# Routing from PSUM, gates on GpSimd, and a 512-column product for W2

## The chip, the cores and the metric

The kernel runs on one core of a Trainium2 chip. Its time is the device time of one execution in microseconds (us); several executions are made and their median is given. The engines are named as the profile names them: PE is TensorE (its weight loads have a row of their own, PEld), DVE is VectorE, ACT is ScalarE, POOL is GpSimd, and SP is the engine that issues most DMA.

## The reference

One transformer-like block on x of 4 x 1024 tokens with 256 features. Attention is a causal circular convolution with one softmaxed weight per position and head; the feed-forward part sends every token to 2 of 8 experts.

```python
xn = layernorm(x)                                   # no gain, no bias
# attention: 16 heads of 16 features
z   = softmax(einsum('bse,he->bsh', xn, W_A) * 0.25, axis=1)
out = conv_causal(z, xn @ W_V.T) @ W_O.T + b_O      # roll of z by i-j, masked to j <= i
# experts: H = 1024, K = 2
probs = softmax(xn @ router_w.T)
vals, idx = top_k(probs, 2)
for e in range(8):
    w = sum(where(idx == e, vals, 0), -1)           # the gate
    y = gelu(xn @ w1[e].T) @ w2[e].T
    ffn += w[:, None] * y
return x + out + ffn
```

## The kernel before

**The front.** 32 pieces of 128 tokens (NT) are normalised, turned by PE, and multiplied by `w_cat`, whose columns hold the 16 attention weights and the 8 router weights. The product stands with its outputs on partitions, so PE turns it back (`logits_turn(h)`, line 694) for each half h of the tokens; that leaves 16 x 32 numbers per partition in a PSUM bank, `ps_lg[0]` or `ps_lg[1]`, which later serve as banks for other things. Half 0 is copied to SBUF (`logits_z`) by ACT (line 601), half 1 by DVE (line 978). DVE then runs `top_two(h)` (lines 962 to 971), some ten small dependent steps, each waiting for the one ahead through one semaphore. From both halves it makes `mask` and its running count (lines 982 and 985), the softmax's sum and reciprocal (994, 995), and the gates `route_t`: mask times exponential (996), times reciprocal (997). After the gates it goes on to the experts' places (line 1002 on), hands `mixed_end` to POOL (line 1018), which makes the column labels (`labels()`, lines 489 to 502, twelve small steps), and builds one-hot matrices (1067, 1071, 1074) that PE multiplies in four blocks into the sorted list of tokens (line 734, among the value products of line 708). With the list (line 1089) POOL gathers the rows of the first tiles of 256 sorted tokens (line 424). The gathered rows hold their gates too: POOL wrote them into the table `xn_table` by eight DMAs (line 508), behind `labels()` in its program.

**The loop.** A tile is 256 sorted tokens of one expert (in tile 31, `MIX`, each half may have its own). The trace's run has 33 tiles. PE does, in this order: W1 (line 850, 48 products, or 96 narrow ones in `MIX`), with gelu on ACT (645, 646) giving f32 and a bf16 high half, and DVE making the low half (1157); in most tiles a convolution of two heads (760, 763) and an output projection (817, 826) of the attention; then W2 for the two halves m of the tile. W2 is kept as a bf16 high half (columns 0 to 255) and low half (columns 256 to 511) side by side in `w2s`. For each of 8 chunks c, three products of 256 columns are added up in one 256-column group: high gelu by low W2 (878), high by high (879), low by high (880). DVE multiplies the sum by the gate into `y` (1179), POOL adds it to `out` by an indirect DMA (457).

**What sets the order.** Every engine's order is written out by hand; semaphores alone tie them. DVE's part of a tile is `gelu_lo` four times, the attention's sums, the split of the rows of tile n+2, gates of n+2, the split of a weight piece (1111), then `y` of m = 0 and m = 1. `y` of tile n waits for the two scatters of tile n-1 (`acc_out`), W2 of tile n waits for `y` of tile n-1, same half.

The two reads of the turned logits and the three products of W2, as they stand:

```python
lg = lgz[:, ts, NH:NH + NE]
...
nc.tensor.matmul(ps_y[m], hi, w2s[:, half[m], c, D:2 * D], start=(c == 0), stop=False)
nc.tensor.matmul(ps_y[m], hi, w2s[:, half[m], c, 0:D], start=False, stop=False)
ins = nc.tensor.matmul(ps_y[m], lo, w2s[:, half[m], c, 0:D], start=False, stop=(c == KH - 1))
```

## Time and profile before

| | us |
|---|---|
| median of 3 runs (lowest, highest) | 517.14 (516.09, 517.25) |
| the profiled execution, whole | 515.92 |
| its span | 514.1 |
| PE busy | 497.0 (97%) |
| DVE, ACT, POOL busy | 267.1, 252.7, 240.9 |
| first W1 product of the loop starts | 68.92 |
| last product ends, about | 505.8 |
| granted clock of PE, mean | 0.994 |

The span is what the trace covers, from the first to the last record; the whole execution is 1.8 us longer. PE's busy share counts a pipelined product from its start to its modelled end, so that the starts, not the busy time, tell what a product costs. The chain of waits follows the end of the execution back to what released each step.

### The profile page before, as it was taken

To read this page: it belongs to the slowest core of one execution; us is meant where nothing else is said; L and a number is where in the kernel's file an instruction comes from. 1 tells how busy PE (TensorE), PEld (TensorE's weight loads), DVE (VectorE), ACT (ScalarE), POOL (GpSimd) and SP (SyncE) were. 2 spreads that over 40 slices of the span, in tenths; PEclk is the share of its full clock that TensorE was granted. 3 is DMA by queue.
4 is the path that set the end of the run, shared out by engine and by line. 5 is a ranking of instruction groups with operands and counts; after the bars stand their busy time and mean duration, and the time that the engine had idled before them with its cause. 6 is when DMAs were issued, how large, how long until landed. Compare 5 with 4: busy or idle time off the path is not lost.

```text
span 514.1 us, 13703 instructions
## 1 busy us (share of the span) xinstructions
PE 497.0 (97%) x4902; PEld 438.3 (85%) x4902; DVE 267.1 (52%) x567; ACT 252.7 (49%) x473; POOL 240.9 (47%) x205
## 2 busy tenths in 40 slices
PE   7999999999999999999999999999999999999993
PEld 6687789999899999999999999999999998888882
DVE  5799855444444555544555454444444455544331
ACT  3967664444344444555555555555544445544240
POOL 2807324444426354444545454545454454554552
PEclk9999999999999999999999999999999999999997
DMA  8995797999889898979798989998999865566654
GB/s 262 435 304 174 227 329 168 270 243 248 226 161 210 156 209 181 214 164 203 177 216 151 197 200 194 168 196 188 202 171 197 193 125 104 84 84 84 85 86 64
DMA packets 91601, 97.03 MB, mean 189 GB/s; under 512 B 40320, under 2 KB 70656, under 8 KB 91456
## 3 DMA queue, kind: packets, MB, share of 16 engines
q1 hardware_dynamic: 73840, 69.20, 52.9%
q0 software_dynamic: 17696, 26.91, 30.7%
q8 instruction: 47, 0.77, 0.6%
q14 instruction: 18, 0.15, 0.1%
HBM read 69.97 MB, written 22.19 MB: 179 GB/s over the span
## 4 chain that ended last, share of the span: by engine, by line
PE 86%; DVE 6%; DMA 2%; POOL 2%; issue 1%; ACT 1%; SPq 0%; POOLq 0%; DVEq 0%
PE bank L850 34%; PE bank L878 11%; PE bank L879 11%; PE bank L880 11%; PE bank L760 6%; PE bank L826 6%; PE bank L763 3%; PE bank L817 2%; DVE stats L905 1%; DMA x_normed<-x 1%; DMA x_sorted<-xn_table,list 1%; PE bank L708 1%; POOL out L457 1%; DVE onehot_v L1074 0%; DVE onehot_r L1067 0%
## 5 line engine op out<-in xcount | busy, mean ns | idle before, releaser
L850 PE MATMUL bank<-xT_split,w1s 128*128 128x256 bf16 (+1 forms) x1632 | 181.8, 270 | 0.9 <-issue 0.9
L645 ACT ACTIVATE gelu<-bank 128x512 f32<-128x512 f32 x132 | 78.8, 597 | 204.6 <-PE bank L850 203.9
L850 PEld LDWEIGHTS bank<-xT_split,w1s 128*128 x1632 | 156.4, 98 | 20.2 <-issue 1.4
L1157 DVE TENSOR_TENSOR gelu_lo<-gelu,gelu_hi 128x512 bf16<-128x512 f32 x132 | 91.6, 694 | 124.8 <-ACT gelu_hi L646 124.8
L424 POOL DMA_INDIRECT x_sorted<-xn_table,list x72 | 87.4, 1213 | 130.2 <-DVE gate L1132 106.5
L880 PE MATMUL bank<-w2s,gelu_lo 128*128 x528 | 143.9, 273 | 0.0
L879 PE MATMUL bank<-w2s,gelu_hi 128*128 x528 | 143.9, 273 | 0.0
L878 PE MATMUL bank<-w2s,gelu_hi 128*128 x528 | 143.9, 273 | 0.0
L457 POOL DMA_INDIRECT out<-y,list x66 | 107.2, 1625 | 60.3 <-DMA out<-attn_rows 29.4
L646 ACT ACTIVATE gelu_hi<-bank 128x512 bf16<-128x512 f32 x132 | 78.2, 592 | 0.0
L1179 DVE TENSOR_SCALAR y<-bank,gate 128x256 f32<-128x256 f32 x66 | 31.7, 481 | 65.5 <-PE bank L880 60.6
L879 PEld LDWEIGHTS bank<-w2s,gelu_hi 128*128 128x128 bf16 x528 | 51.6, 98 | 8.9
L878 PEld LDWEIGHTS bank<-w2s,gelu_hi 128*128 128x128 bf16 x528 | 51.7, 98 | 6.7 <-issue 0.3
L880 PEld LDWEIGHTS bank<-w2s,gelu_lo 128*128 128x128 bf16 x528 | 51.6, 98 | 6.0
L476 POOL DMA_DIRECT2D out<-attn_rows x16 | 20.8, 1302 | 50.1 <-DMA out<-y,list 47.3
L760 PE MATMUL bank<-v_split,toeplitz 128*128 128x256 bf16 (+7 forms) x384 | 41.4, 225 | 0.0
L763 PE MATMUL bank<-v_split,toeplitz 128*128 128x128 bf16 (+7 forms) x384 | 39.2, 195 | 0.0
L760 PEld LDWEIGHTS bank<-v_split,toeplitz 128*128 128x128 bf16 x384 | 32.9, 98 | 1.7 <-issue 0.6
L826 PE MATMUL bank<-w_o,attn_outT 128*128 128x256 f32 x128 | 34.1, 394 | 0.0
L763 PEld LDWEIGHTS bank<-v_split,toeplitz 128*128 128x128 bf16 x384 | 32.3, 97 | 0.2
L708 PE MATMUL bank<-w_v,xnT 128*128 128x256 f32 x128 | 31.0, 384 | 0.0
L708 PEld LDWEIGHTS bank<-w_v,xnT 128*128 128x128 f32 x128 | 23.7, 190 | 4.1 <-issue 0.4
(148 smaller groups left out, 464.5 us busy)
## 6 DMA issues: line engine op xcount, KB each, us to landing
toeplitz<-z_reversed SPq DMA_DIRECT2D x32, 1024.0 KB, 6.9
w_stage<-w1T SPq DMA_DIRECT2D x16, 512.0 KB, 5.0
w_stage<-w2T SPq DMA_DIRECT2D x16, 512.0 KB, 7.0
xn_table<-x_normed SPq DMA_DIRECT2D x8, 512.0 KB, 10.8
out<-attn_rows POOLq DMA_DIRECT2D x16, 256.0 KB
x_normed<-x SPq DMA_DIRECT2D x7, 512.0 KB, 8.1
x_sorted<-xn_table,list POOLq DMA_INDIRECT x72, 4.0
xT_split<-x_halves SPq DMA_TRANSPOSE x66
```

The costliest lines, as they stand in the source:

```text
L424: nc.gpsimd.indirect_dma_start(out=rows_of(n)[:, m, :], out_offset=None, in_=xn_dram[:, :], in_offset=bass.IndirectOffsetOnAxis(ap=idt[:, ...
L457: nc.gpsimd.indirect_dma_start(out=out[:, :], out_offset=bass.IndirectOffsetOnAxis(ap=idt[:, 2 * n + m:2 * n + m + 1], axis=0), in_=y[:, m ...
L645: nc.scalar.activation(act[:, q % 2, :], ps_h[q][:, :], ACT.Gelu)
L646: nc.scalar.activation(gh[:, 2 * q:2 * q + 2, :].rearrange("p c n -> p (c n)"), ps_h[q][:, :], ACT.Gelu).then_inc(gelu_done, 1)
L760: nc.tensor.matmul(ps_c[:, :, k:NJ, c], tz[:, j % 2, h, 0, t], v[:, :, HG * j + h, 0:NJ - k, :].rearrange("p l j d -> p l (j d)"), start=( ...
L763: ins = nc.tensor.matmul(ps_c[:, 0, k:NJ, c], tz[:, j % 2, h, 1, t], v[:, 0, HG * j + h, 0:NJ - k, :], start=False, stop=(k == NJ - 1), sk ...
L826: ins = nc.tensor.matmul(ps_o[o], aoT[:, o, c, :], wo[:, c, :], start=(c == 0), stop=(c == KD - 1))
L850: ins = nc.tensor.matmul(o[:, rows], w1s[:, half[m], wl, k, c * P:(c + 1) * P], xT[:, n % 2, xl, k, rows], start=(k == 0 and wl + xl == 0) ...
L878: nc.tensor.matmul(ps_y[m], hi, w2s[:, half[m], c, D:2 * D], start=(c == 0), stop=False)
L879: nc.tensor.matmul(ps_y[m], hi, w2s[:, half[m], c, 0:D], start=False, stop=False)
L880: ins = nc.tensor.matmul(ps_y[m], lo, w2s[:, half[m], c, 0:D], start=False, stop=(c == KH - 1))
L1157: nc.vector.tensor_tensor(gl[:, 2 * q:2 * q + 2, :].rearrange("p c n -> p (c n)"), act[:, q % 2, :], gh[:, 2 * q:2 * q + 2, :].rearrange(" ...
```

## The change

Three edits. **Routing**: the copy by ACT at line 601 and that by DVE at 978 are gone; `top_two(h)` waits for `lgt_done` and reads its logits in `ps_lg[h]`. `lgread_done` counts the halves that are read, and PE's `values(4)`, which writes into the bank of half 1, waits for two. **Gates**: the two multiplications of 996 and 997 go to POOL, ahead of `labels()`; the first waits for the mask and the exponential, the second for the reciprocal (`psum_done`). DVE goes from the reciprocal to line 1002's step. **W2**: the products of the high half of gelu by both halves of W2 are one product of 512 columns, whose low part stands in its own 256 columns of the bank; DVE multiplies that part by the gate into `y`, then adds the other part times the gate.

```diff
-        lgz = sb("logits_z", [P, NT, NP], F32, zone)
-        ps_y = [psz[:, 0, 0:D], psz[:, 1, 0:D]]
@@ POOL, ahead of labels()
+            pool.wait_ge(mask_done, 1)
+            pool.wait_ge(route_exp, 1)
+            step(nc.gpsimd.tensor_tensor(t8[:, :, :], both[:, :, :].rearrange("p e t -> p t e"), prob[:, :, :],
+                                         ALU.mult))
+            pool.wait_ge(psum_done, 1)
+            nc.gpsimd.tensor_tensor(t8[:, :, :], t8[:, :, :], c32[:, 3, :].unsqueeze(2).to_broadcast([P, NT, NE]),
+                                    ALU.mult).then_inc(gates_done, 1)
             labels()
             pool.wait_ge(gates_done, 1)
@@ ACT
-                if g == 7:
-
-                    a.wait_ge(lgt_done, 1)
-                    nc.scalar.activation(lgz[:, 0:NT // 2, :].rearrange("p t n -> p (t n)"), ps_lg[0][:, :],
-                                         ACT.Copy).then_inc(lgA_done, 1)
@@ PE, values(i)
-                    pe.wait_ge(lgB_done, 1)
+                    pe.wait_ge(lgread_done, 2)
@@ PE, W2
-                        nc.tensor.matmul(ps_y[m], hi, w2s[:, half[m], c, D:2 * D], start=(c == 0), stop=False)
-                        nc.tensor.matmul(ps_y[m], hi, w2s[:, half[m], c, 0:D], start=False, stop=False)
-                        ins = nc.tensor.matmul(ps_y[m], lo, w2s[:, half[m], c, 0:D], start=False, stop=(c == KH - 1))
+                        nc.tensor.matmul(psz[:, m, :], hi, w2s[:, half[m], c, :], start=(c == 0), stop=False,
+                                         skip_group_check=True)
+                        ins = nc.tensor.matmul(psz[:, m, 0:D], lo, w2s[:, half[m], c, 0:D], start=False,
+                                               stop=(c == KH - 1), skip_group_check=True)
@@ DVE, top_two(h)
-                lg = lgz[:, ts, NH:NH + NE]
+                v.wait_ge(lgt_done, h + 1)
+                lg = ps_lg[h][:, :].rearrange("p (t n) -> p t n", n=NP)[:, :, NH:NH + NE]
...
-                        step(nc.vector.scalar_tensor_tensor(t8[:, ts, :], oh[:, ts, 0, :], -BIG, lg, ALU.mult, ALU.add))
+                        nc.vector.scalar_tensor_tensor(t8[:, ts, :], oh[:, ts, 0, :], -BIG, lg, ALU.mult, ALU.add
+                                                       ).then_inc(lgread_done, 1)
+                        v.wait_ge(lgread_done, h + 1)
@@ DVE, after the mask
-            v.wait_ge(lgA_done, 1)
             top_two(0)
-            v.wait_ge(lgt_done, 2)
-            nc.vector.tensor_copy(lgz[:, NT // 2:NT, :].rearrange("p t n -> p (t n)"), ps_lg[1][:, :]).then_inc(lgB_done, 1)
-            v.wait_ge(lgB_done, 1)
             top_two(1)
...
-            step(nc.vector.reciprocal(c[3], c[2]))
-            step(nc.vector.tensor_tensor(t8[:, :, :], both_te, prob[:, :, :], ALU.mult))
-            nc.vector.tensor_tensor(t8[:, :, :], t8[:, :, :], wide(c[3]), ALU.mult).then_inc(gates_done, 1)
+            nc.vector.reciprocal(c[3], c[2]).then_inc(psum_done, 1)
@@ DVE, y
-                    nc.vector.tensor_scalar(y[:, m, :], ps_y[m], gate[:, n % 3, m:m + 1], None,
-                                            ALU.mult).then_inc(y_done, 1)
+                    nc.vector.tensor_scalar(y[:, m, :], psz[:, m, D:2 * D], gate[:, n % 3, m:m + 1], None,
+                                            ALU.mult).then_inc(ylo_done, 1)
+                    v.wait_ge(ylo_done, 2 * n + m + 1)
+                    nc.vector.scalar_tensor_tensor(y[:, m, :], psz[:, m, 0:D], gate[:, n % 3, m:m + 1], y[:, m, :],
+                                                   ALU.mult, ALU.add).then_inc(y_done, 1)
```

On DVE, around the end of `top_two(0)` and the start of `top_two(1)` (`logits_z` is the SBUF copy, `bank` is PSUM), before:

```order
94 L968 SCALAR_TENSOR_TENSOR onehot<-route_cnt,route_q_86 128x16x8
95 L978 COPY logits_z<-bank 128x512
96 L962 TENSOR_REDUCE cols_92<-logits_z 128x16
97 L963 TENSOR_TENSOR route_q_86<-logits_z,cols_92 128x128
98 L965 TENSOR_TENSOR prob<-logits_z,cols_92 128x128
```

and now:

```order
94 L972 SCALAR_TENSOR_TENSOR onehot<-route_cnt,route_q_85 128x16x8
95 L966 TENSOR_REDUCE cols_91<-bank 128x16
96 L967 TENSOR_TENSOR route_q_85<-bank,cols_91 128x128
97 L969 TENSOR_TENSOR prob<-bank,cols_91 128x128
```

The copy is out of the row, and the three steps behind it read the bank. On DVE from the softmax's sum to the experts' places, before:

```order
111 L994 TENSOR_REDUCE cols_92<-prob 128x32
112 L995 RECIPROCAL cols_92<-cols_92 128x32
113 L996 TENSOR_TENSOR route_t_84<-mask,prob 128x256
114 L997 TENSOR_TENSOR route_t_84<-route_t_84,cols_92 128x256
115 L1002 TENSOR_SCALAR per_expert_i<-bank 128x8
```

and now, with POOL's rows of the same place behind it (its DMA of line 420, the two multiplications, the first of `labels()`):

```order
110 L995 TENSOR_REDUCE cols_91<-prob 128x32
111 L996 RECIPROCAL cols_91<-cols_91 128x32
112 L1001 TENSOR_SCALAR per_expert_i<-bank 128x8
```

```order
15 L420 DMA out<-x 16x16384
16 L507 TENSOR_TENSOR route_t_83<-mask,prob 128x256
17 L510 TENSOR_TENSOR route_t_83<-route_t_83,cols_91 128x256
18 L489 TENSOR_TENSOR mixed_end<-mixed_end 128x1
```

The two multiplications left DVE and stand on POOL ahead of its first step for the labels. On PE, the first chunks of W2 of a tile before:

```order
251 L878 MATMUL bank<-w2s,gelu_hi 128x256
252 L879 REGISTER_ALU
253 L879 MATMUL bank<-w2s,gelu_hi 128x256
254 L880 MATMUL bank<-w2s,gelu_lo 128x256
255 L878 REGISTER_ALU
```

and now:

```order
251 L880 MATMUL bank<-w2s,gelu_hi 128x512
252 L882 MATMUL bank<-w2s,gelu_lo 128x256
253 L880 REGISTER_ALU
```

Two products and two weight loads stand where three and three stood, over the same 768 columns.

## Rows read from the trace of the kernel before

**Rows 1.** The page's first part: busy us, share, instructions of each engine

```profile
PE 497.0 (97%) x4902; PEld 438.3 (85%) x4902; DVE 267.1 (52%) x567; ACT 252.7 (49%) x473; POOL 240.9 (47%) x205
```

**Rows 2.** The waits: engine line <- releaser: us in total, times, longest

```profile
DVE cols L962 <- ACT logits_z L601: 2.4, 1, 2.4
PE bank L734 <- DVE onehot_v L1074: 2.2, 2, 1.1
DVE y L1179 <- DMA out<-y,list: 4.6, 2, 3.4
```

**Rows 3.** The chain that ended last, 26 to 75 us: start us, us, what

```profile
26.07 1.06 PE bank L708 x4
...
29.31 0.70 DVE logits_z L978
...
30.03 0.30 DVE cols L962
...
36.45 0.60 DVE route_t L996
...
37.07 0.42 DVE route_t L997
37.49 0.09 DVE per_expert_i L1002
...
44.94 1.17 POOL column_label L502
46.14 0.80 DVE onehot_a L1071
...
59.53 1.07 POOL x_sorted L424
...
68.92 5.41 PE bank L850 x48
```

**Rows 4.** Groups by shape, the front: busy us, mean ns, idle before

```profile
L409 POOL TENSOR_SCALAR x_normed<-x_normed,rstd,minus_mean_rstd 128x256 f32<-128x256 f32 x22 | 11.9, 552 | 9.3 <-DVE minus_mean_rstd L916 9.0
...
L947 DVE TENSOR_REDUCE z_stats<-bank 128x1 f32<-128x512 f32 x2 | 1.4, 678 | 0.0
...
L491 POOL TENSOR_TENSOR mixed_end<-mixed_end 128x1 f32<-128x1 f32 x1 | 1.0, 961 | 0.1
...
L1026 DVE TENSOR_REDUCE pos_f<-rank_of 128x64 f32<-128x512 f32 x1 | 0.7, 685 | 0.0
...
L492 POOL TENSOR_TENSOR mixed_end<-mixed_end 128x1 f32<-128x1 f32 x1 | 0.2, 193 | 0.1
```

**Rows 5.** By stretch: length, busy us of PE, PEld, DVE, ACT, POOL; PEclk, DMA, GB/s

```profile
43.00:44.00 1.00, 1.00 (x6) 0.90 (x5) 0.86 (x5) 0.85 (x2) 0.75 (x3) 1.00 0.00 0
```

**Rows 6.** The chain, 300 to 328 us, on PE in one tile

```profile
305.30 0.11 PE bank L878
...
310.54 5.24 PE bank L850 x48
```

**Rows 7.** Groups by shape, products on PE

```profile
L878 PE MATMUL bank<-w2s,gelu_hi 128*128 x528 | 143.9, 273 | 0.0
...
L718 PE MATMUL bank<-v_split,const_b 128*128 128x512 bf16 x12 | 4.5, 379 | 0.0
```

**Rows 8.** Groups by shape, the product by the gate on DVE

```profile
L1179 DVE TENSOR_SCALAR y<-bank,gate 128x256 f32<-128x256 f32 x66 | 31.7, 481 | 65.5 <-PE bank L880 60.6 <-DMA out<-y,list 4.6
```

**Rows 9.** Instructions in order of time on DVE, 284 to 326 us

```profile
298.42 0.88 DVE L1179 TENSOR_SCALAR y<-bank,gate 128x256 f32<-128x256 f32 x2 [3.44 <-DMA out<-y,list]
299.74 0.69 DVE L1157 TENSOR_TENSOR gelu_lo<-gelu,gelu_hi 128x512 bf16<-128x512 f32 x1 [0.45 <-ACT gelu_hi L646]
...
313.01 0.69 DVE L1157 TENSOR_TENSOR gelu_lo<-gelu,gelu_hi 128x512 bf16<-128x512 f32 x1 [1.94 <-ACT gelu_hi L646]
```

**Rows 10.** Instructions in order of time, the last two of the trace

```profile
505.82 0.48 DVE L1179 TENSOR_SCALAR y<-bank,gate 128x256 f32<-128x256 f32 x1 [2.14 <-PE bank L880]
506.58 1.57 POOL L457 DMA_INDIRECT out<-y,list  x1 [1.01 <-DVE y L1179]
```

More of the change, by code:

```diff
@@ L217, in build @@
         x0_in, = sems("x0_in")
+        ylo_done, = sems("ylo_done")
+        psum_done, = sems("psum_done")
         xT_in = sems("xT_in0 xT_in1")
@@ L221, in build @@
             "consts_done zpad_done stats_done aggr_done std_done rstd_done coef_done xn_done xnp_done")
-        tp_done, evac_done, lg_done, lgT_done, lgt_done, lgA_done, lgB_done, whi_done, wlo_done = sems(
-            "tp_done evac_done lg_done lgT_done lgt_done lgA_done lgB_done whi_done wlo_done")
+        tp_done, evac_done, lg_done, lgT_done, lgt_done, lgread_done, whi_done, wlo_done = sems(
+            "tp_done evac_done lg_done lgT_done lgt_done lgread_done whi_done wlo_done")
         vmm_done, vhi_done, vneg_done, vlo_done = sems("vmm_done vhi_done vneg_done vlo_done")
@@ L970, in top_two @@
                     if i == 0:
-                        step(nc.vector.scalar_tensor_tensor(t8[:, ts, :], oh[:, ts, 0, :], -BIG, lg, ALU.mult, ALU.add))
+                        nc.vector.scalar_tensor_tensor(t8[:, ts, :], oh[:, ts, 0, :], -BIG, lg, ALU.mult, ALU.add
+                                                       ).then_inc(lgread_done, 1)
+                        v.wait_ge(lgread_done, h + 1)
                         left = t8[:, ts, :]
             z_max(0, 0, NJ // 2)
-            v.wait_ge(lgA_done, 1)
             top_two(0)
-            v.wait_ge(lgt_done, 2)
-            nc.vector.tensor_copy(lgz[:, NT // 2:NT, :].rearrange("p t n -> p (t n)"), ps_lg[1][:, :]).then_inc(lgB_done, 1)
-            v.wait_ge(lgB_done, 1)
             top_two(1)
-            both_te = both[:, :, :].rearrange("p e t -> p t e")
             step(nc.vector.tensor_tensor(both[:, :, :], oh[:, :, 0, :].rearrange("p t e -> p e t"),
```

## The prediction, made before the kernel was run

> **What bounds the kernel now.** I read the profile in this order: the busy shares, the waits, the chain, then time-ordered rows of single places.
>
> PE is busy for 497.0 of 514.1 us [rows 1], so no other engine can set the end for long. But a busy PE is not a useful one at each place. The chain of the front [rows 3] shows it: from the last turned logits, 29.31 us, to the gather of the first sorted rows, 59.53, it runs over DVE, and for the labels over POOL. PE fills this time with the value products, and waits for DVE's one-hots now and then (2.2 us in two waits [rows 2]). Behind the gather come the DMA, the turn and W1 of tile 0 at 68.92 [rows 3]. From there on the list of waits has nothing of weight on PE, and the chain is PE's own work, tile after tile, 13.26 us for most of them. So there are three places with three prices. A microsecond off DVE's chain in the front moves the whole loop up by one, as long as PE and DMA of the front can follow. In the loop only PE's own time counts. Behind the last product everything counts that stands between it and the last scatter [rows 10].
>
> **Routing.** The copy of half 1 starts at 29.31 and what follows it at 30.03 [rows 3]: 0.72 us of the chain, gone. What the steps of `top_two` cost from PSUM in place of SBUF is the next question. No row shows these very steps on a bank; the nearest are two reductions of 512 numbers, 678 ns from a bank and 685 ns from SBUF [rows 4]. I take no difference. The bound is 0.05 us either way for each of the four reading steps of half 1, so 0.2 us.
>
> ACT's copy of half 0 held DVE for 2.4 us in all [rows 2], of which some 1.2 us go with the copy; but DVE, then early, waits for half 1 instead, and that comes from PE. ACT is free 0.6 us sooner for turning the last tokens, yet the chain goes into that product from PE's own line 708 [rows 3] and not from ACT: I put 0.1 us down to it, bounds 0 and 0.3. The new wait, `values(4)` for half 1 being read, comes after the sixth step of `top_two(1)`, near 31.2 us. PE reaches that product more than three us later, behind three rounds of value products. It costs nothing.
>
> **Gates.** DVE loses two steps, from 36.45 to line 1002's step, which the trace has at 37.41 (its share of the chain begins at 37.49) [rows 3]: 0.96 us. On POOL the two multiplications have no row. The nearest is one of the same 256 numbers with scalars, 552 ns [rows 4]; with two tensors, one of them read across, I take 0.8 us each, bounds 0.5 and 2. They hide: the first can run from 33.9, when the mask is ready, the second from 35.6 to 36.4, and `labels()` is released at 40.2 less the gain, 38.4. The cover is 2 us; only a multiplication of over 2.8 us would cost. The eight DMAs of the gates stand behind `labels()` as before and move with it.
>
> One thing may bite: POOL's tiny step of line 491 took 961 ns where its like at 492 took 193 [rows 4], and in time it lay under DVE's 1.06 us step with two SBUF inputs. The Trainium skill (SBUF — State Buffer, Who interferes with whom) says the two share a port pair, and that a DVE instruction with two SBUF inputs contends with a GpSimd instruction that reads SBUF. By that rule the second multiplication would hold up DVE's first step of the kind, line 1008's; the trace agrees for POOL as the one held. From line 491's row one such hold is 0.77 us at most; the second multiplication should be over when DVE comes to 1008, 0.8 us behind line 1002. I take 0, bound 0.4.
>
> **What follows in the front.** Sum of the chain: 0.72 + 0.1 + 0.96 = 1.78, say 1.8 us. Can the rest follow? DVE's one-hots need the table's writes landed. They would start near 43.0 in place of 44.85, and between 43 and 44 the DMA already moved nothing [rows 5]; so it just does. PE idled 2.2 us waiting for the one-hots [rows 2], so it can come earlier by at most that before it is itself what is late: 1.8 fits, with 0.4 to spare. The weights, toeplitz loads and the gather are issued from the same chain and move as a block. Line 502's step, 1.17 us of the chain though it handles one number, lies under DVE's one-hot and ends with it; the two shift together. I take 1.8 us, bounds 0.9 (POOL holds DVE once, bank reads cost 0.2, PE's or DMA's share late by 0.3) and 2.2.
>
> **W2.** One tile's W2 and its next W1: the first product of W2 starts at 305.30, W1 at 310.54 [rows 6]. 48 products of 256 columns in 5.24 us are 109.2 ns each. The column's own time comes from the durations: 273 ns for 256 columns, 379 ns for 512 [rows 7], 106 ns for 256 more. So about 2.5 ns of the 109.2 are a charge for each product, whatever its width. The columns stay (768 a chunk), the weight loads run beside the products, and the register step that falls away is the sequencer's, which is ahead. 528 products fewer at 2.5 ns are 1.3 us. Bounds: 0, if the charge is one of columns, and 1.7 (109.2 less 106, 3.2 ns).
>
> TensorE: Matmul & The Clock Gate of the Trainium skill (Wait — 56ns, not 53.3ns?) gives the same fixed charge, about 2.5 ns. The page's section Back-to-back issue gap also states 131 ns a product for a stream of 512-column ones with their loads.
>
> **y.** Each half has one more pass on DVE. The multiplication from a bank takes 481 ns [rows 8]; the added pass has the same size and a gate too, so 0.48 and some 0.03 us between dependent steps: 0.51 us. DVE has room: after `y` of m = 1 it sits idle for 1.94 us before the next `gelu_lo` [rows 9]. That row stands for nearly all tiles. W2 needs the bank of `y` a tile later. Where `y` waited 3.44 us for a scatter and both halves came together at 298.42, `gelu_lo` followed at 299.74 [rows 9]; there it comes 0.7 us late, and W2, at 305.3, does not notice. At the end nothing hides it: `y` at 505.82, the scatter at 506.58 [rows 10]. Plus 0.51 us, bounds 0.4 and 0.7.
>
> **Sum.** -1.8 - 1.3 + 0.5 = -2.6 us. The profiled execution would go from 515.92 to 513.3. The median of the runs lies 1.2 us above it; I apply the difference to the median: 517.14 - 2.6 = **514.5**.
>
> **The rivals.**
> *The front is bound by something else* (PE, ACT's copies among the value products, or a DMA). For it: PE has 0.4 us in hand, the table's writes about as much. Against: most transfers are released by the same chain. The front then gives 0.6 in place of 1.8, and the sum is -1.4: 515.7.
> *The charge is not saved.* If the 2.5 ns go with columns, W2 gives 0 and the sum is -1.3: 515.8. Against: the durations of rows 7.
> *The wide products overlap further.* If consecutive wide products ran into one another, so that the second 256 columns cost next to nothing, each of the 528 pairs would lose up to its 109.2 ns: 58 us, 459. The durations of rows 7 speak against it: 106 ns more for 256 columns more. Chance 0.01. By the skill's 131 ns, above, it would be 46 us and 471.
> *Slower: the scatter chain.* `y` is done 0.5 us later, the scatters wait for it and for each other, the next `y` waits for them, and DVE is blocked in order ahead of `gelu_lo`. Price and point: in the tile of 298.42 `y` may come about 3 us later yet before PE waits for `gelu_lo`; past that every microsecond is one of PE. Waits of this kind are two in the trace, 3.4 us the longest [rows 2]. If the scatters lost 0.5 us a tile over ten tiles and PE paid for 5 us, the sum would be +2.4: 519.5. POOL and its DMA have some 4 us of slack in two tiles, so I give it 0.06.
>
> **How the numbers follow.** Forecast (within 1 us of 514.5) 0.60; front otherwise bound 0.17; charge not saved 0.16; wide overlap 0.01; scatter chain 0.06. A difference under 0.3%, 1.55 us, is about what a measurement of this kernel can't tell from none. The forecast lies beyond it at 2.6; I count 0.58 of its 0.60 as faster and 0.02 as same, of the next two (-1.4, -1.3) 0.11 as faster and 0.22 as same, the wide overlap as faster. Faster 0.70, same 0.24, slower 0.06. The range: bounds of the terms, -2.2 - 1.7 + 0.4 = -3.5 and -0.9 - 0 + 0.7 = -0.2, so 513.6 to 516.9, and the low end taken 0.9 lower, since single runs of before already reach 1.05 below their median. 512.7 to 516.9.
>
> **What would show it.** In the profile after: no idle time of DVE on ACT ahead of `top_two(0)` but one on PE ahead of `top_two(1)`; the step from reciprocal to places without a gap; POOL's two multiplications over before 38; one-hots starting near 43, W1 of tile 0 near 67.1; W2's 32 products in 5.20 us; `y` as two rows of 0.48, and 0.7 us from the last product's end to 1.3. It would be wrong if W1 of tile 0 stays near 68, if W2 keeps 5.24, or if PE waits for `gelu_lo` anywhere in the loop.

## The result, and the profile after

The changed kernel took 511.47 us in the median of 4 runs (510.85 to 512.57), the kernel before beside it 517.19 (516.09 to 517.66). The ratio is 0.9888, with a 95% interval of 0.9873 to 0.9903: 5.7 us, where 2.6 were forecast. Three more comparisons gave 0.9900 [0.9879, 0.9921], 0.9930 [0.9905, 0.9956] and 0.9902 [0.9881, 0.9923]. The faster side was right; the size was off by a factor of two, and the time lies below the range.

The profiled executions are 515.92 and 511.47 us, 4.45 apart. So 1.3 us of the difference of the medians isn't between these two traces.

The first part of the page of the changed kernel answers to [rows 1]: busy us, share, instructions.

```profile
PE 492.0 (97%) x4341; PEld 385.8 (76%) x4374; DVE 296.9 (58%) x630; ACT 252.2 (49%) x472; POOL 242.5 (48%) x207
```

PE is 5.0 us less busy, but 33 of its 528 wide products have no record in this trace (a later trace of the changed kernel, `after_again`, has all of them and 493.6 us), so this number is rough. DVE is 30 us busier, by the second pass of `y`, and that costs nothing in the loop. The waits (engine line <- releaser: us in total, times, longest) answer to [rows 2]:

```profile
DVE cols L966 <- PE bank L696: 2.6, 2, 1.3
...
DVE y L1178 <- DMA out<-y,list: 1.5, 2, 1.0
...
PE bank L736 <- DVE onehot_v L1073: 0.9, 1, 0.9
```

The first: DVE waits for PE's turned logits and no longer for ACT's copy, as forecast. The last: PE's wait for the one-hots fell from 2.2 to 0.9 us, so a good part of the slack that the prediction counted on is used up. The chain of the front, against [rows 3]:

```profile
25.30 1.06 PE bank L710 x4
...
27.99 0.45 PE bank L696 x4
28.54 0.30 DVE cols L966
...
34.56 0.35 DVE cols L996
35.18 0.55 DVE per_expert L1003
...
42.67 1.18 POOL column_label L502
43.87 0.80 DVE onehot_a L1070
...
57.25 1.07 POOL x_sorted L424
...
64.03 0.66 PE bank L748 x4
66.49 5.41 PE bank L852 x48
```

Between the last turned logits and `cols` there is no step any more. This execution also started its value products 0.77 us earlier (25.30 in place of 26.07), ahead of everything that the change touches. From the first value product, the 1.06 us row, to the first gather it is 31.95 us against 33.46, 1.51 less. (The chain counts that product 0.07 us late; by its own start, used from here on, the two are 32.02 and 33.53.) W1 of tile 0 is 2.43 us earlier in all, 1.66 without that head start.

On DVE, in order of time, the place where the gates' steps stood, and below it POOL's two multiplications:

```profile
34.56 0.35 DVE L996 RECIPROCAL cols<-cols 128x32 f32<-128x32 f32 x1
34.83 0.10 DVE L1001 TENSOR_SCALAR per_expert_i<-bank 128x8 int32<-128x8 f32 x1
...
35.18 0.53 DVE L1003 CAST per_expert<-per_expert_i 128x8 f32<-128x8 int32 x1
```

```profile
33.33 0.85 POOL L507 TENSOR_TENSOR route_t<-mask,prob 128x256 f32<-128x256 bf16 x1 [9.68 <-DVE mask_prefix L986]
35.06 0.63 POOL L510 TENSOR_TENSOR route_t<-route_t,cols 128x256 f32<-128x256 f32 x1 [0.88 <-DVE cols L996]
```

The multiplications take 0.85 and 0.63 us, for 0.8 each forecast. The cast of 8 numbers takes 0.53 us and ends just behind POOL's second multiplication; with nothing of POOL beside it, it takes 0.17 (the run `gate_late`, below).

In the loop, groups by shape (busy us, mean ns; the wide product's with 495 of its 528 records):

```profile
L880 PE MATMUL bank<-w2s,gelu_hi 128*128 x495 | 163.0, 379 | 0.0
L882 PE MATMUL bank<-w2s,gelu_lo 128*128 x528 | 143.9, 273 | 1.9 <-issue 0.2
```

The wide product has the 379 ns of [rows 7], and a chunk of 768 columns takes 0.325 us where three products took 0.327. A full tile goes from 13.26 to 13.22 us. From W1 of tile 0 to W1 of the mixed tile, the one with two experts, it is 411.75 us before and 410.5 after: 1.25 us for 31 tiles, which is the forecast charge.

The rest is around the mixed tile. These are PE's rows before, between its last product of W2 and W1 of the last tile:

```profile
493.97 0.27 PE L880 MATMUL bank<-w2s,gelu_lo 128*128 x1
494.95 0.72 PE L850 MATMUL bank<-xT_split,w1s 128*128 128x256 bf16 x5 [0.71 <-issue]
```

and after:

```profile
489.84 0.27 PE L882 MATMUL bank<-w2s,gelu_lo 128*128 x1
489.95 0.71 PE L852 MATMUL bank<-xT_split,w1s 128*128 128x256 bf16 x5
```

Products follow each other by 0.11 us; before there were 0.98. Ahead of the last tile PE's sequencer loads the number of used tiles (line 311), compares and branches (314) and loads the expert's number (830, now 832). The rows of one line in the trace (ns; at what time), of before and of after:

```profile
L311 PEldq TENSOR_LOAD <-tile_place x1: 303/303/303, 493.0 to 493.0; - x1
L830 PEldq TENSOR_LOAD <-tile_place x1: 569/569/569, 493.8 to 493.8; - x1
```

```profile
L311 PEldq TENSOR_LOAD <-tile_place x1: 297/297/297, 487.8 to 487.8; - x1
L832 PEldq TENSOR_LOAD <-tile_place x1: 428/428/428, 488.6 to 488.6; - x1
```

From the first load to the next tile's W1 the sequencer needs 1.92 us before (493.03 to 494.95). It came to this place 1.1 us before PE was ready for that W1, so PE had to wait; after, it came 2.15 us before, and PE didn't. This was in no term of the sum, and the experiments are mostly about it.

### The profile page after: what moved, and what is told of

It reads as the page before. It is cut to its first block, busy times and chain, and to the rows that moved or that the text cites. A ratio compares the mean times of both kernels' runs of the same rounds, so it can differ in the third digit from the quotient of the medians.

```text
span 509.7 us, 12408 instructions
## 1 busy us (share of the span) xinstructions
PE 492.0 (97%) x4341; PEld 385.8 (76%) x4374; DVE 296.9 (58%) x630; ACT 252.2 (49%) x472; POOL 242.5 (48%) x207
## 4 chain that ended last, share of the span: by engine, by line
PE 77%; DMA 9%; DVE 6%; POOL 2%; issue 2%; ACT 1%; SPq 0%; POOLq 0%; DVEq 0%
PE bank L852 30%; PE bank L880 18%; PE bank L882 11%; PE bank L762 6%; PE bank L828 5%; DMA out<-y,list 4%; PE bank L765 3%; DMA out<-attn_rows 3%; PE bank L819 1%; DVE stats L908 1%; POOL out L457 1%; DMA x_sorted<-xn_table,list 1%; DMA x_normed<-x 1%; PE bank L710 1%; DVE onehot_v L1073 0%
## 5 line engine op out<-in xcount | busy, mean ns | idle before, releaser
L880 PE MATMUL bank<-w2s,gelu_hi 128*128 x495 | 163.0, 379 | 0.0
L880 PEld LDWEIGHTS bank<-w2s,gelu_hi 128*128 128x128 bf16 x528 | 51.5, 98 | 59.1 <-issue 0.6
L1181 DVE SCALAR_TENSOR_TENSOR y<-bank,gate,y 128x256 f32<-128x256 f32 x66 | 31.9, 484 | 2.4
L1140 DVE TENSOR_TENSOR attn_rows<-bank,b_o 128x256 f32<-128x256 f32 x32 | 13.4, 422 | 23.7 <-PE bank L828 19.8
```

Source lines behind the costliest of these rows:

```text
L880: nc.tensor.matmul(psz[:, m, :], hi, w2s[:, half[m], c, :], start=(c == 0), stop=False, skip_group_check=True)
```

## The experiments

PE's sequencer is the part that goes through the program, loads registers, branches, and hands the products over to PE; how far it is ahead of PE is called its lead here. Theory A: PE's sequencer runs ahead of PE by a number of products, not by a time. Wider products are more time ahead, and hide what the sequencer does in between. Rival B: the parts are not additive. Rival C: the gap closed for another reason. All times of one comparison are from one chip; "the span W1 to W2" is from W1 of tile 0 to the start of the last product of W2, 436.59 us before and 433.98 after in the first traces.

### Each part alone

`routing_only` has this, and no copies (an extract):

```
-                lg = lgz[:, ts, NH:NH + NE]
+                v.wait_ge(lgt_done, h + 1)
+                lg = ps_lg[h][:, :].rearrange("p (t n) -> p t n", n=NP)[:, :, NH:NH + NE]
```

> The kernel before with the routing's part alone: top_two reads the turned logits in PSUM, both copies are gone. By the accounting of the two traces (theory A) this is 0.72 us of the copy and about 0.1 us of ACT: W1 of tile 0 comes 0.8 us earlier, measured from the start of the front's chain, the time is 0.6 to 1.0 us shorter, and the gap of about 0.9 us between the mixed tile's last W2 product and the last tile's first W1 product stays. The rival (theory B: the effects of the parts are not additive, the front gains only when both parts come together) would give 0 to 0.3 us here.

Ratio 0.9980 [0.9970, 0.9989], 515.49 against 516.41 us: 0.9 us. From the first value product to the first gather 0.68 us less. The gap stays.

`gates_only` moves the two multiplications to POOL (the first is shown):

```
-            step(nc.vector.tensor_tensor(t8[:, :, :], both_te, prob[:, :, :], ALU.mult))
-            nc.vector.tensor_tensor(t8[:, :, :], t8[:, :, :], wide(c[3]), ALU.mult).then_inc(gates_done, 1)
+            step(nc.gpsimd.tensor_tensor(t8[:, :, :], both[:, :, :].rearrange("p e t -> p t e"), prob[:, :, :],
+                                         ALU.mult))
```

> The kernel before with the gates' part alone: GpSimd multiplies both * prob and by the reciprocal, DVE stops behind the reciprocal. Theory A: DVE loses 0.96 us between the reciprocal and the first step of the places; the multiplications on POOL take 0.85 and 0.65 us, and the second holds one of DVE's casts for about 0.35 us, so W1 of tile 0 comes 0.6 to 0.9 us earlier and the time falls by as much. The gap of 0.9 us behind the mixed tile stays. Rival: if POOL's hold of DVE is more than one cast here, 0.2 us or less remains.

Ratio 0.9985 [0.9975, 0.9994], 0.65 us. The front is 0.73 us shorter to the first gather, with the same cast of 0.53 us in it.

`w2_only` has the product of 512 columns and the two passes of `y` (an extract):

```
-                        nc.tensor.matmul(ps_y[m], hi, w2s[:, half[m], c, D:2 * D], start=(c == 0), stop=False)
-                        nc.tensor.matmul(ps_y[m], hi, w2s[:, half[m], c, 0:D], start=False, stop=False)
+                        nc.tensor.matmul(psz[:, m, :], hi, w2s[:, half[m], c, :], start=(c == 0), stop=False,
+                                         skip_group_check=True)
```

> The kernel before with W2's part alone: products of 512 columns for gelu's high half and y in two passes. Theory A (PE's sequencer runs ahead by a number of instructions; fewer and wider products are more time ahead, which hides the branch and the register loads ahead of the last tile): loop -1.3, the gap of 0.9 us ahead of the last tile closes and the mixed tile is 1.3 us shorter in all, tail +0.5 to +0.7, so 1.9 to 2.3 us shorter, and the trace has no gap at the mixed tile's end. Rival C (the gap closed because the front or a transfer moved, not because of the products' width): the gap of 0.9 us is still there, and the time is 0.7 us shorter. Together with the other two single parts, theory A's sum is 3.5 to 4.2 us; if the three sum to 5.7 as the medians do, something in the runs' medians is real that the one pair of traces doesn't show.

Ratio 0.9947 [0.9928, 0.9966], 514.01 us: 2.4 us. The gap is gone and the span W1 to W2 433.76, 2.8 less than before; the tail, from the last product's start to the last scatter's, grew from 1.07 to 1.59. So rival C falls: W2's edit alone closes the gap, with the front as before.

`front_only` has routing and gates, and W2 as before.

> Routing and gates together, W2 and y as before. Theory A: 1.5 us in the front (first value product to first gather 32.0 in place of 33.5), nothing else; the gap of 0.9 behind the mixed tile stays; time 1.3 to 1.6 us shorter, the sum of the two single parts. Rival B (the parts are worth more together): over 2.2 us.

Ratio 0.9958 [0.9943, 0.9972]: 2.3 us, more than the 1.57 of the two medians alone. But the trace has 32.03 us from the first value product to the first gather where before has 33.53, so 1.5 us, beside 0.68 + 0.73 = 1.41 for the two parts; the span W1 to W2 is 436.78, as before. By its median this run has what rival B expected (over 2.2 us). The intervals of the three ratios are wide enough for both readings (2.3 us has 1.4 to 2.9). I take it that the parts add up, since the traces say so; the runs' times don't decide. The medians of the three single parts add up to 4.0 us.

### Is it the sequencer?

`no_branch` is the kernel before, with the load of the number of tiles, the comparison and the branch ahead of the last tile left out on PE alone:

```
-            for_tiles(pe, tile)
+            for_tiles(pe, tile, sure=MAYBE + 1)
```

> The kernel before, but PE runs the last tile, which this data always uses, without the comparison and the branch ahead of it; the other engines keep theirs. Nothing else is changed. Theory A (the gap of 0.9 us ahead of the last tile is PE's sequencer, which loads the count of tiles, compares and branches and then loads the expert's number, and is less time ahead than these take): the gap shrinks to 0.3 us or nothing, and the time falls by 0.6 to 1.0 us. Rival C (the gap is something that the last tile's products wait for, a transfer or a weight): it stays at 0.9 us and the time does not move.

The last product of W2 starts at 494.09 and W1 at 494.20: no gap, and the span W1 to W2 is 436.08. The time, however, moved by 0.2 us only (ratio 0.9995 [0.9981, 1.0009]), which neither shows the 0.6 to 1.0 us expected nor excludes them. The trace bears theory A out, the times don't decide.

`mix_narrow` is the changed kernel, with three products of 256 columns in the mixed tile alone (an extract):

```
-                        nc.tensor.matmul(psz[:, m, :], hi, w2s[:, half[m], c, :], start=(c == 0), stop=False,
+                        if n == MIX:
+                            nc.tensor.matmul(psz[:, m, D:2 * D], hi, w2s[:, half[m], c, D:2 * D], start=(c == 0),
```

> The changed kernel, but in the mixed tile alone, the last one before the branch, gelu's high half has two products of 256 columns again in place of one of 512. The same columns, 16 products more. Theory A (the sequencer's lead is a number of instructions): the gap of some 0.9 us between the mixed tile's last W2 product and the last tile's first W1 product is back, the time is 0.8 to 1.3 us longer than the changed kernel's. Rival C (the gap came from something else): no gap, and 16 x 2.5 ns = 0.04 us longer, which is none.

PE, in order of time:

```profile
490.78 0.27 PE L888 MATMUL bank<-w2s,gelu_lo 128*128 x1
491.81 0.83 PE L852 MATMUL bank<-xT_split,w1s 128*128 128x256 bf16 x6 [0.76 <-issue]
```

The gap of 0.9 us is back, with every other tile wide. So it is the width of the products just ahead of the branch. What the width does there is not quite theory A's fixed number. Counted in PE's rows, the load of line 311 starts with 8 or 9 products not yet begun where the mixed tile's W2 is narrow (in all seven such traces in which it stands there), and with 13 where it is wide (in all nine): the mixed tile's own W1 has used the lead up (next section), and over W2 the sequencer gets further ahead of wide products than of narrow ones.

The time expected, 0.8 to 1.3 us longer, did not come: 512.30 us beside 512.12, with four runs each and intervals of 1 us to either side, so that 0.9 us isn't excluded. One thing that can take the gain shows at the end of the trace of `after_again`, the changed kernel on the same chip.

> The changed kernel, unaltered, as the yardstick of this call: 4.5 us (theory A, what the two traces account for, with 0.8 us in it that the traces had by chance at the start of the front) to 5.7 us (the first medians) shorter than before. Theory A says 3.7 to 4.5 for the median of several rounds.

DVE's last rows, `y` of the last tile:

```profile
500.92 0.48 DVE L1178 TENSOR_SCALAR y<-bank,gate 128x256 f32<-128x256 f32 x1 [1.72 <-DMA out<-y,list]
501.44 0.48 DVE L1181 SCALAR_TENSOR_TENSOR y<-bank,gate,y 128x256 f32<-128x256 f32 x1
501.89 0.48 DVE L1178 TENSOR_SCALAR y<-bank,gate 128x256 f32<-128x256 f32 x1
```

`y` waits 1.72 us for the scatter of the mixed tile to land, and the last scatter starts 2.54 us behind PE's last product. In `mix_narrow` PE is 0.75 us later (502.33 against 501.58), `y` waits for no scatter, and the last scatter starts 0.2 us *earlier* (503.93 against 504.12). With no gap, DVE comes to this `y` 8.3 us behind the mixed tile's last product; in the kernel before it was 9.2 and more. The scatter landed 8.0 us behind that product in `after_fourth` and held nothing, but 9.1 in `after` and 9.9 in `after_again`, where it held `y`. So closing the gap uses up about 0.9 us of slack, and then it depends on the execution whether the chain of scatters sets the end: in two of the four traces of the changed kernel it does, in `after_third` and `after_fourth` it doesn't. That is the prediction's slower rival; it came at the end, and took a part of the gain in those traces. That it is why the two medians are alike is not shown.

`last_narrow`, the last tile alone with narrow products and one pass of `y`, was to buy back the longer tail.

> The changed kernel, but the last tile keeps products of 256 columns and one pass of y. Theory A: the tail, from the last product's end to the last scatter, goes back from 1.3-1.5 to about 0.8 us (-0.5), the charge of 16 products comes back (+0.04): 0.3 to 0.5 us shorter than the changed kernel. Rival: in the changed kernel's trace the chain of the scatters ends nearly together with PE's; then only 0.15 us is gained, since the scatter of the mixed tile's second half and not PE holds the last y.

513.18 us beside 512.12, ratio 0.9925 [0.9906, 0.9943]: nothing gained of the 0.3 to 0.5 us expected, and if anything 1 us lost, with intervals that overlap. `y` waits 1.53 us for a scatter, and the tail is 1.81 us for 1.07 in the kernel before. From the last scatter's start to the end of the execution it is 10.80 us where the changed kernel has 9.1 to 9.2; whether that last landing was late by chance I leave open. The lean tail doesn't help while the scatters are what is late.

`two_wide` is the kernel before with wide products, and two passes of `y`, in the mixed tile and the one ahead of it alone: 32 of the 528 products fewer.

> The kernel before, with products of 512 columns and y in two passes in two tiles only: the one before the mixed tile and the mixed tile itself. 32 products of 528 fall away, so the charge is 0.08 us. Theory A (PE's sequencer is some 19 to 20 products ahead, whatever their width): the first wide tile makes the lead at the mixed tile's W1 longer by 20 x (0.162 - 0.109) = 1.06 us, and its W1 products of 128 columns, which PE runs faster than they are delivered, take 1.06 us less; the second closes the gap of 0.9 us ahead of the last tile. The mixed tile takes some 2.0 us less from its first W1 product to the last tile's, and the time falls by 1.4 to 2.0 us, which is most of what the W2 part gives as a whole. Rival (what W2 gives is spread over its products): 0.1 to 0.2 us.

Ratio 0.9967 [0.9957, 0.9978], 1.5 us for 32 products fewer, with 435.20 from W1 to W2. All 528 give 2.4 (`w2_only`). So the rival, a gain spread over the products (0.1 to 0.2 us here), falls: what counts most is that these two tiles have wide products.

### The mixed tile's own W1

The gap is 0.9 to 1.3 us; `two_wide` gives more. The rest is in the mixed tile itself. This is its W1 in the chain of the kernel before:

```profile
480.67 8.11 PE bank L850 x96
```

It has 96 products of 128 columns, which PE can run every 0.056 us (48 in 2.68 us), but which are delivered every 0.088 (48 in 4.25 us, in the chain of `after_again`):

```profile
478.81 2.68 PE bank L852 x48
481.54 4.25 PE bank L852 x48
```

Here the sequencer's lead is used up, and what was taken from it before, two loads of expert numbers that stop the sequencer for 0.3 to 1.1 us each, isn't made up again. The table has, for each trace with the loads at this place, the time from the tile's first product of W1 to its last of W2; the two loads; the tile less the loads; and the lead, from the start of the first load to PE's first product of W1.

| W2 ahead of the mixed tile | trace | tile | two loads | tile less loads | lead |
|---|---|---|---|---|---|
| narrow | before | 13.46 | 0.76 | 12.70 | 1.94 |
| narrow | before_again | 13.61 | 1.13 | 12.48 | 2.13 |
| narrow | gates_only | 13.63 | 0.99 | 12.64 | 1.99 |
| narrow | front_only | 13.59 | 0.93 | 12.66 | 1.94 |
| narrow | no_branch | 13.65 | 1.16 | 12.49 | 2.15 |
| narrow | routing_only | 13.63 | 1.63 | 11.99 | 2.63 |
| wide | two_wide | 12.91 | 1.42 | 11.49 | 3.01 |
| wide | w2_only | 12.74 | 1.22 | 11.52 | 3.01 |
| wide | after | 13.00 | 1.41 | 11.60 | 3.01 |
| wide | after_again | 12.30 | 0.73 | 11.57 | 3.01 |
| wide | after_third | 12.52 | 0.95 | 11.57 | 3.01 |
| wide | after_fourth | 12.39 | 0.82 | 11.57 | 3.01 |
| wide | gate_late | 12.80 | 1.22 | 11.57 | 3.01 |
| wide | mix_narrow | 12.33 | 0.71 | 11.62 | 3.01 |
| wide | last_narrow | 12.68 | 1.10 | 11.57 | 3.01 |

With one constant for narrow and one for wide, added to its two loads, the tile agrees within some 0.1 us, but for `routing_only`; the constants lie 1.05 us apart. The last column says why: tile less loads plus lead is 14.50 to 14.65 us in all 15 traces. In `routing_only` the two loads ran through the whole lead of about 1.9 us and PE idled 0.7 us ahead of this W1, which is in its 2.63; in `before_again` and `no_branch` it idled 0.2.

The lead itself is a number of products. Counted in PE's rows, 17 products have not yet begun, and one is running, when the sequencer starts on a tile's first load, in each of tiles 1 to 31 of every trace in which the load stands there. With narrow products these are 1.9 us where PE doesn't idle (478.6 and 480.51 before), with wide ones 2.9 to 3.0 us (475.6 and 478.65 in `after_again`). The first loads of the mixed tile in these two traces:

```profile
L830 PEldq TENSOR_LOAD <-tile_place x1: 421/421/421, 478.6 to 478.6; - x1
```

```profile
L832 PEldq TENSOR_LOAD <-tile_place x1: 404/404/404, 475.6 to 475.6; - x1
```

The Trainium skill (Advanced Engine Details and Errata, Engine Queue Depths) gives TensorE's queue as 64 instructions deep. With their weight loads, 17 to 18 products are some 36; the trace agrees that it is a number and not a time, not on the figure.

To test the agreement, the two loads are moved ahead of W2 of the tile before, in both kernels (an extract):

```
-                half = [e, pe.value_load(tei[0:1, NTILE:NTILE + 1], min_val=0, max_val=NE - 1)] if n == MIX else [e, e]
+                half = mixed.pop() if n == MIX else experts(n)
...
+                if n == MIX - 1:
+                    mixed.append(experts(MIX))
```

> The changed kernel, but PE loads the mixed tile's two expert numbers ahead of W2 of the tile before it, not ahead of the mixed tile's W1. Theory A: a load stops PE's sequencer (0.3 to 1.1 us each) and eats lead; ahead of W1's 128-column products, which PE runs faster than they are delivered, the lead isn't made up again, but in W2 it is. The mixed tile, from its first W1 product to its last W2 product's start, took 11.49 to 11.62 us plus the two loads in six traces with a wide W2 ahead, so it is to take 11.6 to 11.8 here, 0.7 to 1.2 less than in the changed kernel; PE ends earlier by as much, and the last scatter by 0 to 1 us, as the chain of scatters lets it. Rival D (the spread of the mixed tile has another cause, and its agreement with the loads' time is chance): it takes 12.3 to 13.0 as before.

> The same move of the two loads in the kernel before. Its mixed tile took 12.48 to 12.70 us plus the two loads in six traces; theory A gives 12.5 to 12.8 us here, 0.7 to 1.1 less, with the gap of 0.9 us behind it unchanged, and as its scatters have slack at the end the time falls by 0.7 to 1.1 us. Rival D: 13.5 to 13.6 us in the tile and no difference.

The mixed tile takes 12.24 us in the changed kernel and 12.23 in the kernel before. For the kernel before that is 1.2 to 1.4 us less, more than expected; for the changed one 0.06 to 0.8 less, and not the 11.6 to 11.8 expected. Rival D, chance agreement, falls with the first. Theory A was right on the cause and wrong on how far it goes: once no load stands ahead of W1, the queue is full of W1's own products whatever came before (over its first twenty products the sequencer is 15 to 17 products ahead in both traces), and the tile takes 12.2 us with either width. So the constant of 11.6 plus the loads holds down to this floor (the lowest trace with loads, 0.73, is at 12.30).

The times: `hoist_before` 516.45 against 516.95, ratio 0.9996 [0.9980, 1.0012]: no gain measured, where 0.7 to 1.1 us were expected. In its trace the gap ahead of the last tile is 1.55 us, not the 0.9 expected (its two loads took 0.74 us each), and the tail 2.40 in place of 1.07, `y` waiting 2.13 us for a scatter. PE's gain of the mixed tile is given back at both places. `hoist_after` 511.29 us, ratio 0.9886 [0.9865, 0.9907], beside 511.66 and 0.9902 for the changed kernel: the best of all kernels here by its median, but not to be told from the changed kernel.

### POOL's multiplications behind the labels

`gate_late` is the changed kernel with `labels()` between the two multiplications, so that the second comes behind the labels:

```
+            labels()
             pool.wait_ge(psum_done, 1)
             nc.gpsimd.tensor_tensor(t8[:, :, :], t8[:, :, :], c32[:, 3, :].unsqueeze(2).to_broadcast([P, NT, NE]),
                                     ALU.mult).then_inc(gates_done, 1)
-            labels()
```

> The changed kernel, but POOL runs the labels before the gates' two multiplications. Theory A (a POOL multiplication with two tensors holds DVE's cast beside it, 0.53 us in place of 0.17): the cast of the places is 0.17 us again, and the list 0.36 us earlier; the multiplications then lie beside DVE's one-hots, where POOL or DVE is held for 0.3 to 0.8 us each. Net with W1 of tile 0 between 0.3 us earlier and 0.5 us later. If W1 of tile 0 comes 0.36 us earlier and nothing is held, POOL's place ahead of the labels was what cost; if it comes later, the one-hots are the more sensitive place.

The cast, with no step of POOL beside it:

```profile
35.94 0.17 DVE L1003 CAST per_expert<-per_expert_i 128x8 f32<-128x8 int32 x1
```

and later, under DVE's one-hots, on POOL and on DVE:

```profile
42.65 1.54 POOL L501 TENSOR_SCALAR column_label<-tile_label 128x38 f16<-128x38 f32 x2
```

```profile
44.50 1.20 DVE L1070 TENSOR_TENSOR onehot_a<-column_label,place_col 128x1216 f16<-128x1216 f16 x1 [0.41 <-POOL column_label L502]
```

So it was POOL's multiplication that held the cast, for 0.36 us. Moved, it costs more. The labels don't show it: line 501's two steps take 1.54 us for 0.57, but line 502's, behind them, 0.19 for 1.17, so the same hold fell on another step. Beside the multiplication, now at 44.43 to 45.06, the one-hot takes 1.20 us for 0.79, and the first gather comes 0.28 us later against the first value product (32.30 for 32.02). 512.29 us beside 512.12. By the trace the change's own place for the multiplication is the better one; the times don't tell the two apart.

### What the medians hold beyond the traces

> The kernel before, unaltered, for a second trace of it and as a yardstick for what chance does. By the rows of the other traces: from the first value product of the routing (26.00 us in the first trace) to the first gather 33.5 us, from there to W1 of tile 0 9.2 us, or 10.3 where a toeplitz load lands late; then 436 to 437 us to the last W2 product, of them 13.0 us plus the time of the expert number's load (0.4 to 0.8) in the mixed tile and a gap of 0.9 to 1.0 behind it; 1.07 to the last scatter. The ratio to itself is 1 within 0.2%.

> The changed kernel once more, on the chip of the other runs of this call. Theory A: front -1.5 us, charge -1.3, PE's lead -1.1 in the mixed tile's W1 and -0.9 behind it, y +0.5, up to 1 more at the end where the chain of scatters is late: 3.3 to 4.3 us shorter. If the ratio again says 5.3 to 5.7, something that the traces do not show is still missing from the account.

> The changed kernel as the yardstick for the two runs beside it, and one more pair of medians: theory A says 3.9 us shorter than before by the mean of the traces (front 1.4, PE 3.4, tail -0.8), 4.4 to 5.7 by the medians so far.

`before_again` came out at a ratio of 1.0000 [0.9988, 1.0012] to itself. `after_third` was 0.9930 [0.9905, 0.9956], 512.48 against 516.84, and `after_fourth` 0.9902 [0.9881, 0.9923], 511.66 against 516.95. There are now two profiled executions of before (515.92, 516.43) and four of the changed kernel (511.47, 513.25, 512.48, 511.33). The means, in us:

| stretch | before | after | difference |
|---|---|---|---|
| to the first value product | 26.02 | 25.78 | -0.24 |
| from there to the first gather | 33.53 | 32.02 | -1.51 |
| from there to W1 of tile 0 | 9.31 | 9.75 | +0.45 |
| W1 of tile 0 to the last W2 product | 436.99 | 433.55 | -3.44 |
| from there to the last scatter | 1.07 | 1.88 | +0.81 |
| to the end of the execution | 9.27 | 9.15 | -0.12 |

That is -4.05 us, and 516.18 less 512.13 is 4.05. The 3.44 us of the loop are 1.33 up to the mixed tile, 0.98 in it, 1.10 in the gap behind it and 0.03 in the last tile. The four comparisons of the runs give 4.4 to 5.7 us. Both traces of before lie at the low end of the medians of its runs (516.4 to 517.4). What the slower of its runs do differently isn't known, since there are traces of two executions only: 0.3 to 1.7 us stay open.

The first line lies ahead of what the change touches, and is chance. The third line has a chance part too. In two of the four traces W1 of tile 0 comes 10.1 and 10.5 us behind the gather instead of 9.2; in `after_again` the chain there goes over the second toeplitz transfer and not over the gather:

```profile
51.40 4.81 DMA z_reversed<-z_split
...
56.65 9.63 DMA toeplitz<-z_reversed
66.33 0.28 PE bank L762
68.29 5.41 PE bank L852 x48
```

`w2_only`, whose front is that of before, had the same (10.3). So it doesn't come with the change.

## Why the prediction was too small

**Routing.** Right in the main. The copy's 0.72 us went, the steps of `top_two` cost the same from PSUM as from SBUF (0.30 us of chain for `cols` in [rows 3] and after), the new wait of PE cost nothing. Alone it gave 0.68 us to the first gather, where 0.8 with the 0.1 for ACT was forecast; the 0.1 isn't seen.

**Gates.** The 0.96 us of DVE went, and 0.17 more: from the reciprocal's start to the cast's it is 1.75 us before and 0.62 after. The multiplications hid, at 0.85 and 0.63 us. What failed is the term for POOL's hold of DVE, 0 with a bound of 0.4 at line 1008 (now 1007). POOL was done with its second multiplication when DVE came there, as forecast, but not when DVE came to the cast of line 1003, 0.77 us ahead of it, and that was held for 0.36 us. I had looked for steps with two inputs in SBUF only. The Trainium skill (SBUF — State Buffer, Who interferes with whom), weighed there for steps with two SBUF inputs, also names casts, in their two-port mode, among those that can contend with GpSimd, and says that whoever is first blocks the other; the trace agrees with 0.53 us for 0.17; whether the cast ran in that mode it doesn't show.

**The front's sum.** 1.8 forecast, 1.51 measured to the first gather, the same within 0.02 us in every pair of traces. It is 0.72 for the copy and 1.13 - 0.36 = 0.77 for the gates: the hold is missing, and so is the 0.1 for ACT, and the 0.17 more of the gates makes up a part. That the rest follows was right for most, with PE's wait down to 0.9 us; the toeplitz transfer is the one that now and then comes last, up to 1.2 us late.

**W2's charge.** Right: 1.25 us in the loop for 1.3, by 2.5 ns for each product saved. The rows that the prediction names for it give 109.2 - 106 = 3.2 ns, and 1.7 us; its 2.5 ns doesn't follow from them, and was right all the same. The wide products did not overlap further.

**The step that failed.** "In the loop only PE's own time counts", and "the register step that falls away is the sequencer's, which is ahead". I counted PE's rows in a normal tile, and gave the two places where the sequencer is *not* ahead enough no term: W1 of the mixed tile, and the branch ahead of the last tile. There the width of the products ahead of them is worth 1.05 and 0.9 to 1.3 us, together more than all of the charge. The trace of before held both: an idle time of 0.71 us by "issue" ahead of the last W1, which the prediction doesn't mention, and 8.1 us for 96 products of 128 columns, 84 ns each where 56 would do. Both say that PE waits for instructions, and a change that lets it do the same work with fewer of them helps just there.

**y and the tail.** +0.5 forecast, +0.52 where PE sets the end, 0.81 in the mean of the four traces. The rest is the scatter rival. It was priced in the loop, where it has slack and did nothing; it acts at the end, where what PE wins beyond the slack is taken back if a scatter lands late. A chance of 0.06 was for the wrong place.

**The range** held the bounds of the terms that were there. It had no room for a term that was left out, and none for the medians lying apart from the one trace.

## What to carry to other kernels

When a change takes instructions off TensorE, look for where TensorE waits for its sequencer: idle times by "issue", and groups whose products follow each other more slowly than their columns ask for. Here register loads and branches cost nothing while the lead of some 18 products covered them, so wide products ahead of them were worth far more than the 2.5 ns saved on each. Then look at what ends next to the end, here a chain of scatters: what PE wins beyond its slack isn't seen in the time.

## What the runs showed of the hardware that I had not expected

- At the first load of each of tiles 1 to 31, PE's sequencer was 17 products ahead, not counting the running one, whether they had 256 columns (1.9 us) or 512 and 256 in turn (2.9 to 3.0 us). Behind the mixed tile, whose W1 uses the lead up, it was 8 or 9 ahead over narrow products and 13 over wide ones.
- A load of one number into a register of PE's sequencer took from 0.30 to 1.27 us in these traces, and the passage over a load, a branch and another load 1.9 to 2.5 us where PE had to wait for it. The mixed tile's two loads make its time differ by up to 0.7 us between executions of the changed kernel.
- Products of 128 columns with a weight load each, and two register steps for every three of them, ran every 56 ns while the sequencer was ahead, and every 88 ns once its lead was used up.
- A multiplication of 0.63 us on POOL made a cast of 8 numbers on DVE take 0.53 us for 0.17.
